# Splitting C on ScalarE and a later release of the gate's bank in a state-space stage

### What does this kernel compute?

```
xi, z = split(x @ Win);  xi = silu(causal_conv(xi))
dt_in, B, C = split(xi @ Wx)            # 8, 16 and 16 columns
dt = softplus(dt_in @ Wdt + bdt)
h_t = exp(dt_t * A) * h_(t-1) + (dt_t * xi_t) * B_t     # 256 channels x 16 states
y_t = sum over states of h_t * C_t, plus xi_t * D
out = (y * silu(z)) @ Wout
```

### What was edited?

ScalarE, which already copied m_xd out of PSUM, now also writes the bf16 high part of C twice from the same bank (to C_hi and to Cs), and later the middle part twice from C_rest. VectorE keeps the two subtractions, which are now two pieces, "rest" and "lo", in different slots. The wait of VectorE for its own gate product, with the release of its bank, becomes a piece of its own, "z0_read" and "z1_read", one slot later. In the forward unit z1 moves ahead of xd on TensorE and ScalarE, dt0 a slot later on TensorE, z1 a slot later on VectorE; "move" and its neighbours on ScalarE are shifted.

```diff
@@ -1563,18 +1563,19 @@
 
 
     PE_AT = ({0: ["xT"], 1: ["c0:0"], 2: ["c0:1", "o:0", "c0:2"], 7: ["o:1", "c0:3"], 8: ["o:2"], 10: ["z0"], 11:
-              ["c1:0", "c1:1", "c1:2", "c1:3"], 14: ["xd:0", "xd:1", "z1"], 16: ["dt0"], 18: ["dt1"], 21: ["yT:0"],
+              ["c1:0", "c1:1", "c1:2", "c1:3"], 14: ["z1", "xd:0", "xd:1"], 17: ["dt0"], 18: ["dt1"], 21: ["yT:0"],
               22: ["yT:1"], 24: ["m0"], 27: ["m1"]},
              {0: ["f:0", "xT"], 1: ["f:1", "c1:0"], 2: ["c0:0"], 3: ["c1:1", "c1:2"], 6: ["c0:1"], 7: ["c1:3"], 8:
               ["c0:2"], 9: ["c0:3"], 12: ["z0"], 14: ["z1", "xd:0", "xd:1"], 16: ["dt0"], 17: ["dt1"], 21: ["o:0"],
               23: ["o:1", "o:2"]})
-    ACT_AT = ({1: ["xT"], 12: ["c0"], 13: ["o"], 14: ["z0"], 16: ["o_norm", "c1"], 19: ["xd", "z1"], 21: ["dt0"], 25:
-               ["dt1", "exp", "yT"], 27: ["log"], 29: ["m1"], 30: ["move"], 31: ["m0"]},
+    ACT_AT = ({1: ["xT"], 12: ["c0"], 13: ["o"], 14: ["z0"], 16: ["o_norm", "c1"], 18: ["z1"], 19: ["xd"], 21: ["dt0"], 25:
+               ["dt1", "exp", "yT"], 27: ["log"], 28: ["move"], 29: ["m1"], 31: ["m0"]},
               {2: ["xT"], 3: ["f"], 8: ["f_norm"], 12: ["c1"], 14: ["c0"], 15: ["f_out"], 16: ["z0"], 18: ["z1",
-               "xd"], 22: ["dt0"], 23: ["dt1"], 24: ["exp"], 26: ["log", "o"], 31: ["move", "o_norm"]})
-    DVE_AT = ({0: ["y"], 11: ["o_stats"], 14: ["z0", "u"], 16: ["z1"], 23: ["split", "e"], 30: ["dtu"]},
-              {2: ["y", "f_stats"], 8: ["f_affine"], 13: ["u", "z0"], 15: ["z1"], 22: ["e"], 25: ["split", "o_stats"],
-               28: ["dtu"]})
+               "xd"], 22: ["dt0"], 23: ["dt1"], 24: ["exp"], 26: ["log", "o"], 28: ["move"], 31: ["o_norm"]})
+    DVE_AT = ({0: ["y"], 11: ["o_stats"], 14: ["z0", "u"], 15: ["z0_read"], 17: ["z1"], 18: ["z1_read"], 22: ["rest"], 23:
+               ["e"], 29: ["lo"], 30: ["dtu"]},
+              {2: ["y", "f_stats"], 8: ["f_affine"], 13: ["u", "z0"], 14: ["z0_read"], 15: ["z1"], 16: ["z1_read"], 21: ["rest"],
+               22: ["e"], 25: ["o_stats"], 28: ["dtu"], 29: ["lo"]})
     POOL_AT = ({4: ["gated"], 15: ["o_pow"], 31: ["dt", "far"]},
                {8: ["f_pow"], 13: ["out_pow"], 14: ["gated"], 26: ["dt"], 30: ["o_pow"], 31: ["far"]})
     LAST = ("y", "gated", "o", "o_stats", "o_pow", "o_norm")
@@ -1584,7 +1585,7 @@
         for what in at[d].get(k, []):
             name = what.split(":")[0]
             kind = name if name in PREP else ("o" if name in LAST else ("f" if name[0] == "f" and name != "far" else name))
-            if kind in ("u", "move", "exp", "log", "split", "e", "dtu", "dt", "far"):
+            if kind in ("u", "z0_read", "z1_read", "move", "exp", "log", "rest", "lo", "e", "dtu", "dt", "far"):
                 kind = "xT"
             if kind == "out_pow":
                 kind = "f"
@@ -1649,7 +1650,7 @@
         s_pf = {k: sem(f"side{k}_read") for k in (6, 7)}
         s_u = sem("u"); s_tz = [sem(f"tanh_gate{c}") for c in range(NC)]; s_sz = sem("gate", 2); s_xd = sem("xd")
         s_cc = sem("conv", 2)
-        s_hi = sem("C_hi"); s_mid = sem("C_mid"); s_Cs = sem("C_lo"); s_Csh = sem("C_moved", 2)
+        s_hi = sem("C_hi"); s_rest = sem("C_rest"); s_mid = sem("C_mid"); s_Cs = sem("C_lo"); s_Csh = sem("C_moved")
         s_Bd = sem("B_stored", 16); s_Bb = [sem(f"B_spread{d}", 16) for d in range(2)]
         s_ab = sem("abs", 4); s_z = sem("exp_abs"); s_w1 = sem("one_plus"); s_ln = sem("log"); s_e = sem("correction")
         s_d1 = sem("log_corrected"); s_dr = sem("dt_raw"); s_dtu = sem("dtu"); s_dt = sem("dt")
@@ -1909,15 +1910,16 @@
                     o, free = src("xd")
                     act.wait_ge(s_Bd.sem, s_Bd.at(n))
                     act.wait_ge(s_Cs.sem, s_Cs.at(n))
-                    act.activation(xd[:], o[0:XM, :], ACT.Copy).then_inc(free, 1)
+                    act.wait_ge(s_C.sem, s_C.at(n - 1))
+                    act.activation(xd[:], o[0:XM, :], ACT.Copy)
+                    act.activation(ch_hi[CROW:, :], o[CROW:CROW + NS, :], ACT.Copy).then_inc(s_hi.sem, 1)
+                    act.activation(Cs[0:NS, d, :], o[CROW:CROW + NS, :], ACT.Copy).then_inc(free, 1)
                     act.wait_ge(s_pf[7].sem, s_pf[7].at(at("xd")[1] + 1))
                     act.sem_inc(s_xd.sem, 1)
                 if what == "move":
-                    act.wait_ge(s_C.sem, s_C.at(n - 1))
-                    act.wait_ge(s_hi.sem, s_hi.at(n + 1))
-                    act.activation(Cs[0:NS, d, :], ch_hi[CROW:, :], ACT.Copy).then_inc(s_Csh.sem, 1)
-                    act.wait_ge(s_mid.sem, s_mid.at(n + 1))
-                    act.activation(Cs[32:32 + NS, d, :], ch_mid[CROW:, :], ACT.Copy).then_inc(s_Csh.sem, 1)
+                    act.wait_ge(s_rest.sem, s_rest.at(n + 1))
+                    act.activation(ch_mid[CROW:, :], ch_r[CROW:, :], ACT.Copy).then_inc(s_mid.sem, 1)
+                    act.activation(Cs[32:32 + NS, d, :], ch_r[CROW:, :], ACT.Copy).then_inc(s_Csh.sem, 1)
                 if what in ("dt0", "dt1"):
                     c = int(what[2])
                     o, free = src(what)
@@ -2022,21 +2024,22 @@
                     k, m = at(what)
                     v.wait_ge(s_tz[c].sem, s_tz[c].at(n + 1))
                     v.wait_ge(s_yz.sem, s_yz.at(n - 1))
-                    v.scalar_tensor_tensor(sz[:, d, c, :], tz[:, c, :], 1.0, banks[k], ALU.add, ALU.mult).then_inc(ch.sem, 1)
-                    v.wait_ge(ch.sem, ch.next())
+                    v.scalar_tensor_tensor(sz[:, d, c, :], tz[:, c, :], 1.0, banks[k], ALU.add, ALU.mult).then_inc(s_sz.sem, 1)
+                if what in ("z0_read", "z1_read"):
+                    c = int(what[1])
+                    k, m = at(what[:2])
+                    v.wait_ge(s_sz.sem, s_sz.at(n, c + 1))
                     v.sem_inc(s_pf[k].sem, 1)
-                    v.sem_inc(s_sz.sem, 1)
-                if what == "split":
+                if what == "rest":
                     v.wait_ge(s_xd.sem, s_xd.at(n + 1))
+                    v.wait_ge(s_hi.sem, s_hi.at(n + 1))
                     v.wait_ge(s_Csh.sem, s_Csh.at(n))
+                    c = slice(CROW, CROW + NS)
+                    v.tensor_tensor(ch_r[c, :], xd[c, :], ch_hi[c, :], ALU.subtract).then_inc(s_rest.sem, 1)
+                if what == "lo":
+                    v.wait_ge(s_mid.sem, s_mid.at(n + 1))
                     v.wait_ge(s_C.sem, s_C.at(n - 1))
                     c = slice(CROW, CROW + NS)
-                    v.tensor_copy(ch_hi[c, :], xd[c, :]).then_inc(s_hi.sem, 1)
-                    v.wait_ge(s_hi.sem, s_hi.at(n + 1))
-                    v.tensor_tensor(ch_r[c, :], xd[c, :], ch_hi[c, :], ALU.subtract).then_inc(ch.sem, 1)
-                    v.wait_ge(ch.sem, ch.next())
-                    v.tensor_copy(ch_mid[c, :], ch_r[c, :]).then_inc(s_mid.sem, 1)
-                    v.wait_ge(s_mid.sem, s_mid.at(n + 1))
                     v.tensor_tensor(Cs[c, d, :], ch_r[c, :], ch_mid[c, :], ALU.subtract).then_inc(s_Cs.sem, 1)
                 if what == "e":
                     v.wait_ge(s_w1.sem, s_w1.at(n + 1))
@@ -2109,7 +2112,7 @@
                 ins.then_inc(ch.sem, 1)
                 v.wait_ge(ch.sem, ch.next())
                 v.sem_inc(s_A.sem, 1)
-                for what in ("u", "z0", "z1", "split", "e", "dtu"):
+                for what in ("u", "z0", "z0_read", "z1", "z1_read", "rest", "lo", "e", "dtu"):
                     prep(v, ch, use_first, 0, 0, what)
 
             def work(v, ch, at, what, i, g, l, d):
@@ -2142,7 +2145,7 @@
                 for d, names in ((0, ("y", "o_stats")), (1, ("f_stats", "f_affine"))):
                     for what in names:
                         work(v, ch, lambda name: use(NG, d, name), what, TURNS, NG, 0, d)
-            of_unit, of_group = 3 + 2, 2 + 3 + 2
+            of_unit, of_group = 2, 2 + 3 + 2
             looped(dve, s_dve, TURNS, 4 * of_unit + 2 * of_group, prologue, turn, tail)
 
         @block.gpsimd
```

### What did one profiled run look like?

The page is one execution under the profiler, slowest core; times in us unless marked ns, Lnnn a source line. Parts: engine busy times, 40 slices in busy tenths (PEclk is TensorE's granted clock), DMA queues, the critical chain, the costliest instruction groups (busy, mean ns, idle before and its releaser), DMA issues. The chain is left out here.

```text
span 5514.6 us, 104615 instructions
## 1 busy us (share of the span) xinstructions
PE 4032.9 (73%) x29692; PEld 2318.9 (42%) x29692; DVE 4394.4 (80%) x8517; ACT 2740.3 (50%) x6405; POOL 3137.7 (57%) x3426
## 2 busy tenths in 40 slices
PE   5777787777777877775788958885465888698843
PEld 2333233333323333232466636664464666466611
DVE  5999999999999999997688867764245777676678
ACT  3545554554555545553577724444564555344434
POOL 6877777777777777785677732324553222333302
PEclk8999899998998989988899969996786888799955
DMA  2111111111011101110566446654125555365511
GB/s 83 66 43 58 68 67 48 54 67 68 33 68 67 67 37 65 68 66 13 92 113 106 80 90 111 110 102 146 53 86 99 93 103 100 74 115 107 99 39 31
DMA packets 320201, 420.84 MB, mean 76 GB/s; under 512 B 40000, under 2 KB 301713, under 8 KB 309137
## 3 DMA queue, kind: packets, MB, share of 16 engines
q1 hardware_dynamic: 315536, 408.35, 31.9%
q0 software_dynamic: 4352, 8.95, 0.5%
HBM read 307.65 MB, written 109.58 MB: 76 GB/s over the span
## 5 line engine op out<-in xcount | busy, mean ns | idle before, releaser
L2199 POOL TENSOR_TENSOR m_h<-m_dtu,m_Bb 128x512 f32<-128x512 f32 x1024 | 1589.8, 1581 | 225.8 <-PE bank L1834 218.9
L1834 PE MATMUL bank<-m_h,ident 128*128 128x512 f32 x2048 | 1215.6, 684 | 497.3 <-DVE m_h L2098 484.3
L1834 PEld LDWEIGHTS bank<-m_h,ident 128*128 128x128 f32 x2048 | 361.6, 206 | 1162.5 <-DVE m_h L2098 1016.6
L2092 DVE TENSOR_TENSOR_SCAN m_h<-m_dA,m_h 128x512 f32<-128x512 f32 x512 | 755.2, 1475 | 6.3 <-DVE m_sz L2025 6.3
L2098 DVE TENSOR_TENSOR m_h<-m_h,bank 128x512 f32<-128x512 f32 x1024 | 672.3, 657 | 5.3 <-DVE m_h L2092 2.9
L2092 DVE TENSOR_TENSOR_SCAN m_h<-bank,m_h 128x512 f32<-128x512 f32 x512 | 620.5, 1212 | 28.1 <-DVE m_sz L2025 11.8
L1981 ACT ACTIVATE bank<-m_dt,m_A 128x512 f32<-128x512 f32 x512 | 352.4, 688 | 494.7 <-DVE m_h L2092 436.1
L1981 ACT ACTIVATE m_dA<-m_dt,m_A 128x512 f32<-128x512 f32 x512 | 367.2, 717 | 430.6 <-DVE m_h L2092 426.8
L688 DVE TENSOR_REDUCE x_nm<-bank 128x4 f32<-128x308 f32 x512 | 242.8, 474 | 182.3 <-PE bank L359 179.2
L531 ACT ACTIVATE x_sm<-bank,x_nm 128x77 f32<-128x77 f32 x1024 | 317.9, 335 | 59.9 <-DVE x_nm L688 59.4
L688 DVE TENSOR_REDUCE f_nm<-bank 128x4 f32<-128x512 f32 x256 | 175.8, 688 | 119.2 <-PE bank L359 118.6
(11 more groups left out here) (425 smaller groups left out, 10400.9 us busy)
## 6 DMA issues: line engine op xcount, KB each, us to landing
m_Bb<-m_B SPq DMA_DIRECT2D x32, 4096.0 KB, 12.1
x_Ks<-x_k_parts SPq DMA_DIRECT2D x32, 462.0 KB
x_q_parts<-x_qp SPq DMA_DIRECT2D x32, 384.0 KB, 4.1
x_Qs<-x_q_parts SPq DMA_DIRECT2D x32, 384.0 KB
f_Ks<-f_k_parts SPq DMA_DIRECT2D x16, 768.0 KB
a_Ks<-a_k_parts SPq DMA_DIRECT2D x16, 768.0 KB
x_xp<-x_stage SPq DMA_DIRECT2D x32, 256.0 KB
x_Qs<-x_q_parts SPq DMA_DIRECT2D x32, 256.0 KB
```

Source lines behind the costliest of these rows:

```text
L1834: pe.matmul(banks[4 + c], ident[:], h[:, k % RING, :], start=(s == 0), stop=(s == NS - 1)).then_inc(s_ya.sem, 1)
L2092: v.tensor_tensor_scan(h[:, k % RING, :], decays[k % AHEAD], h[:, k % RING, :], 0.0, ALU.mult, ALU.add).then_inc(s_h.sem, 1)
L2199: pool.tensor_tensor(h[:, k % RING, :], dtu[:, d, c, :], Bb[:, d, s, :], ALU.mult).then_inc(s_dB.sem, 1)
```

### What were the times without the change?

| what | before |
|---|---|
| time, median of 3 | 5520.02 us |
| time of the profiled execution | 5516.31 us |
| its span | 5514.6 us |
| VectorE (DVE) busy | 4394.4 us, 80% |
| TensorE (PE) busy | 4032.9 us, 73% |
| GpSimd (POOL) busy | 3137.7 us, 57% |
| ScalarE (ACT) busy | 2740.3 us, 50% |
| scan, decay from PSUM, L2092 | 1212 ns each |
| scan, decay from SBUF, L2092 | 1475 ns each |
| multiply by C, L2098 | 657 ns each |

### What was expected?

VectorE was taken to bound the state-space stage. Copies leaving it (58 us) plus the gate (34 us) gave 92 us, less some 10 us for returning waits: 5520 - 82 = 5438 us, range 5410 to 5480 us.

### Did it help?

New time over old: 0.9834, so faster.

| what | before | after |
|---|---|---|
| time, median of 4 | 5519.35 us | 5426.53 us |
| span of the profiled execution | 5514.6 us | 5427.1 us |
| ratio of the times, 95% interval | | 0.9834 (0.9819 to 0.9848) |
| state-space stage, first to last m_yd on VectorE | 2428.1 us | 2327.5 us |

The kernel became 1.7% faster, 93 us by the medians. The last row is read from VectorE's timeline, from the start of the first pair of m_yd (the operation that closes a unit) to the start of the last pair: the stage became 100.6 us shorter, so all of the gain arose there; what lies outside this stretch, most of it untouched by the change, took some 13 us more in this execution.

The account below looks back on a forecast made before the run.

Parts of the forecast that it names:

- VectorE sets the pace and ScalarE has room: State-space stage: VectorE busy 382 of 400 us, ScalarE 205, so work leaving VectorE shortens the stage almost one for one.
- the two copies that leave VectorE: Copies making C's high and middle parts (1.14 and 0.95 us) leave VectorE: 1.8 us a unit, 58 us over 32 units.
- The gate, 34 us: Gate products' waits and the tanh wait go: forward unit gains 1.3 us, backward about 0.8 us; 34 us for 16 pairs.
- The new stall of 1.8 us at the spread of C behind the projection: Forward unit: m_xd waits for z0's release, a slot after m_u, so VectorE stalls about 1.8 us for C's spread.
- The prediction's way to slower: Later release and m_xd semaphore hold TensorE; VectorE stands 4 us more a unit, 128 us, ending near 5565 us; slower 0.04.
- The 10 us taken off for waits that come back elsewhere: Some 10 us subtracted from the 92 us sum for waits that come back at other operations.

### Why was the prediction right, and where its steps missed?

The prediction said 5438 us (5410 to 5480 us), a gain of 82 us; the gain was 93 us, 1.7%.

**VectorE sets the pace and ScalarE has room, so what leaves VectorE shortens the stage: right.** The stage became 100.6 us shorter, VectorE stayed busy at 385 of 400 us, and four operations of 0.6 us a unit on ScalarE, where there had been two, delayed the decays little (the scans that read them from PSUM stood 8.3 us for ScalarE from 160 to 2300 us, 7.7 us before).

**The main cause of the gain, the two copies that leave VectorE: right, and the size came out.** The prediction counted 1.8 us a unit, 58 us. With the splitting put back on VectorE alone the kernel took 5499.7 us, 58 us more by the ratios (0.9939 against 0.9834, with some 43 to 72 us left by the intervals); with the splitting on ScalarE as the only change it gained 0.92%, 51 us. The reason given for the size held only in part. The prediction took 0.3 us off the copies' 2.1 us because the subtraction left behind might take over their wait. The subtractions took over nothing, they became shorter (1.18 and 1.51 us before, 0.93 us each after), so that VectorE's work on the splitting fell by 2.9 us a unit, 93 us, and the 51 to 58 us are what was left of that. Some of the rest is seen in longer scans and in the stand ahead of m_yd, named below. So 58 us was partly luck. When the four operations stood apart on VectorE they took 3.2 us a unit, in a row 5.8 us, and the two kernels took the same time within their intervals (0.9922 and 0.9939).

What the copies and the scans wait for is read from the trace, not from a run of its own. All scans after, 160 to 2300 us (minimum, median and maximum in ns):

```profile
L2095 DVE TENSOR_TENSOR_SCAN m_h<-m_dA,m_h x454: 1206/1217/2295, 159.4 to 2299.3; 128x512 f32<-128x512 f32 x152
L2095 DVE TENSOR_TENSOR_SCAN m_h<-bank,m_h x453: 1204/1209/1225, 161.1 to 2297.6; 128x512 f32<-128x512 f32 x151
```

A scan whose decay comes from PSUM never takes more than 1225 ns; one with both operands in SBUF takes up to 2295 ns, and the copies went from 0.42 us to 1.81 us beside a GpSimd operation. Of the 512 scans from SBUF 200 took over 1300 ns, and during each of these a GpSimd operation was under way; of the 512 scans from PSUM over 460 ran beside one, and none took over 1225 ns. The Trainium skill, page "SBUF — State Buffer", section "SBUF: two separate sides", says that VectorE and GpSimd share a pair of ports as an exclusive lock that is held for a whole instruction, which a VectorE operation needs in a 2-port mode, or with two SBUF inputs against a GpSimd operation that reads SBUF, as GpSimd's inputs m_dtu and m_Bb do here; by that rule the PSUM scans would never wait, and the trace agrees (1225 ns at most). No run here took GpSimd's work away.

**The gate, 34 us: right as a sum, wrong in its parts.** With VectorE splitting C, the gate's changes alone gave 0.61%, 34 us; on top of the splitting they gave 0.74%, 41 us; the intervals leave 12 us and 19 us either way. The prediction added them up wait by wait: 0.6 and 0.4 us behind the products and 2.1 us for the tanh in the forward unit, 0.8 us in the backward one. They do not add. With only the order of z1 put back the changed kernel took 5427.4 us (0.9811), although the wait for the tanh was back with 20 us; with only the releases put back it took 5432.3 us (0.9831), although VectorE waited for its own products again. Only with both put back did it lose 41 us. The traces show where the time went. With the order of z1 put back, 20.0 us of waiting for the tanh came and 18.7 us went: 8.7 us ahead of the multiply by C, 4.5 us ahead of m_yd and 5.5 us in the scans from SBUF. With the releases put back, 19.2 us of stands came, ahead of m_u and of scans, and 19.3 us went, 7.5 us ahead of the multiply by C, 4.2 us ahead of m_yd and 7.6 us in m_u itself. With both put back this return was missing: the scans stood 37.5 us where they stand 13.9 us in the changed kernel, mostly for their decays, and, where they read from SBUF, took 1537 ns instead of 1507. Why a stand in one place shortens another was not tried by itself; the three engines wait for each other's pieces there, and GpSimd, which can run freely while VectorE stands, may be a part of it. Over a forward and a backward unit together VectorE stood 7.2 us with both put back, 4.9 or 5.0 us with either, and 4.7 us in the changed kernel: one part removes some 2.2 us, and the second adds next to nothing.

**The new stall of 1.8 us at the spread of C behind the projection: this step failed.** The prediction let the projection m_xd wait for the first release, a slot after m_u, took it at its 3.73 us, and from there on counted 4.7 us to the end of the spread of C (its own numbers, 5.9 less 1.28 us, give 4.6 us). Neither half came true. The release is written a slot later but came 0.04 us after its product, 1.7 us before m_u ended, in all 16 forward units, and the projection started 0.05 to 0.15 us after m_u. With that release written right behind m_u nothing changed (5437.2 us, ratio 0.9835). From the start of the projection to the end of the spread behind it passed 3.0 us in the unit shown (999.65 to 1002.69). The projection itself took 1.96 us there, and 2.3 us in the mean of 14 forward units, 3.5 us before.

There is a stall, 0.84 us a forward unit in the mean over units 3 to 30, but it stands ahead of the multiply in slot 21, behind dt0 and dt1, and has another cause. dt0 shares a bank with z1 and waits for the second gate product, which in the forward unit now stands a slot later. TensorE stood 19.4 us ahead of dt0 in the changed kernel, 15 times, each time until the release of that product, and 0.3 us before. With z1 back behind the projection and the second product in its old slot it stood 4.4 us there, and the wait for the spread of C fell from 10.2 to 1.5 us. ScalarE's two further operations ahead of the semaphore of m_xd are not the cause: with the splitting back on VectorE, and so without them, TensorE still stood 19.1 us ahead of dt0, and the stall was there with 7.5 us. The prediction's way to slower, a TensorE held by that semaphore, did not come about either. What z1's order and the product's slot each contribute was not separated.

Two stretches after (start:end, length, busy us and instructions of PE, PEld, DVE, ACT and POOL, then the granted clock, DMA share, GB/s):

```profile
1000.00:1004.00 4.00, 3.56 (x9) 1.10 (x7) 4.00 (x4) 2.12 (x4) 2.17 (x3) 1.00 0.00 0
...
1008.00:1012.00 4.00, 4.00 (x6) 1.00 (x4) 4.00 (x6) 2.71 (x5) 1.05 (x1) 0.51 0.94 393
```

and before, in the stretch of the projection:

```profile
1038.00:1042.00 4.00, 3.48 (x4) 1.30 (x5) 3.89 (x5) 0.72 (x1) 0.00 (x0) 0.50 0.00 0
```

Before, TensorE had stood 4.11 us ahead of the projection and ran it at a granted clock of 0.50, the 1.2 GHz level. After, z1 is done in that time, TensorE stands 2.04 us, and the projection ran at 1.00, the 2.4 GHz level. The low level comes a little later instead, behind the stand of 1.92 us ahead of dt0. There dt1 and the adding up run at 0.51 (two matmul records in 2.07 us, 1.02 us at the full clock), and the spread of C comes late. TensorE's clock is so part of why the stall of 1.8 us never came: the term was sized with the duration of a slow moment.

**The 10 us taken off for waits that come back elsewhere: counted twice.** Such waits did come: over the whole stage the stand ahead of m_yd grew from 10.3 to 27.8 us, and the scans from SBUF took 771.0 us instead of 755.2 us. The first goes with the splitting: with the splitting back on VectorE in its old slots, and the gate changed, it was as short as before (8.2 us from 160 to 2300 us, 9.0 us before, 25.4 us after). But all this is already inside the 58 and the 34 us that the runs measured; taking 10 us off once more made the forecast of 82 us smaller than the 93 us measured.

### What carries over to other kernels?

On the engine that sets the pace, an operation was worth its undisturbed time plus part of its waiting when it was taken off the engine (here 0.8 to 0.9 us for a copy of 0.42 us that took 0.95 to 1.14 us), while moving it within the same engine was worth nothing that could be measured. A release written further down an engine's stream takes the wait off the engine and need not come later: look in the trace when the semaphore was really counted up before a delay is charged for it. Waits in one loop of engines don't add up: undo each part of such a change by itself and all of them together before any is called the cause. A duration of TensorE that goes into a sum carries the clock of its moment; a piece that follows a shorter stand may take half as long.

### What was not expected of the hardware?

- VectorE's queue counts a semaphore up ahead of the engine. The release of a gate product came 0.04 us after the product's end in all 64 cases, whether it was written right behind the product, behind m_u, or behind the scan and the multiply of the next slot; in the forward unit m_u still ran for 1.7 us.
- The same projection (four matmul records of 96 x 512 in f32) took 3.73 us at a granted clock of 0.50 and 1.96 us at 1.00. What stood ahead of it was a stand of TensorE of 4.11 us in one case and 2.04 us in the other; a stand of 1.92 us elsewhere was followed by 0.51.
- ScalarE copies 16 x 512 in 0.59 us from PSUM and in 0.63 us from SBUF, a copy of 96 x 512 in 0.59 us.
- Two orders of the same work, one of which waits 20 us longer for the tanh over the stage, ran in the same time.
